# Graph attention: destinations in chunks with all heads inside, row norms within the aggregations, residuals kept in SBUF

## The edit

The first aggregation goes through three chunks of destinations, of 4, 3 and 3 tiles, with the four heads inside each, so that whole rows of a chunk are complete when its last head is. VectorE takes statistics of a head's rows as they are evicted, and norms the rows of a chunk between the steps of the next one (`RowNorm`); the last chunk's rows are normed behind the loop. The calculation of the bound for the next layer's f16 scale is put in the second group. The second aggregation does the same for its 5 chunks, with the rows normed two chunks later. The separate norm stages and their DRAM round trips are gone: the residual products go into `h1` and `rows` in SBUF, on VectorE instead of ScalarE, and `x` is loaded into `rows` during the turn. A scratch tile of `Maxima` has one buffer instead of two.

```diff
+def turn_pair_phase(nc, name, rows, blocks, ident, f_hi, f_lo, scale, after=None, load=None):
...
+                if load:
+                    sp.dma_start(load[0][:, :, :], load[1].rearrange("(t p) d -> p t d", p=P)).then_inc(load_s, 16)
+                if follower:
                     follower.sync_end(sp)
+                if load:
+                    sp.wait_ge(load_s, 16)
 
...
+class RowNorm:
...
+    def begin(self, v):
+        v.memset(self.eps[:, :], EPS).then_inc(self.stats_s, 1)
+        self.stats_n += 1
+
+    def piece_stats(self, v, t, k, row):
+        v.bn_stats(self.stats[:, t, k, :], row[:, k * self.piece:(k + 1) * self.piece]).then_inc(self.stats_s, 1)
+        self.stats_n += 1
+
+    def aggregate(self, v, t0, nt):
+        v.wait_ge(self.stats_s, self.stats_n)
+        for t in range(t0, t0 + nt):
+            v.bn_aggr(self.moments[:, t, :], self.stats[:, t, :, :].rearrange("p a b -> p (a b)"))\
+                .then_inc(self.moments_s, 1)
+
+    def deviation(self, act, t0, nt):
+
+        act.wait_ge(self.moments_s, t0 + nt)
+        act.activation(self.dev[:, t0:t0 + nt], self.moments[:, t0:t0 + nt, 1], ACT.Sqrt, bias=self.eps[:, 0:1])\
+            .then_inc(self.dev_s, 1)
+
+    def invert(self, v, t0, nt):
+        self.inv_n += 1
+        v.wait_ge(self.dev_s, self.inv_n)
+        v.reciprocal(self.inv[:, t0:t0 + nt], self.dev[:, t0:t0 + nt]).then_inc(self.inv_s, 1)
+
+    def step(self, v, t, k, y, gain, shift, sink, relu):
+
+        if k == 0:
+            v.wait_ge(self.inv_s, self.inv_n)
+            i = v.scalar_tensor_tensor(out=y, in0=y, scalar=self.moments[:, t, 0:1], in1=gain, op0=ALU.subtract, op1=ALU.mult)
+        else:
+            v.wait_ge(self.step_s, self.after[t, k - 1])
+            if k == 1:
+                i = v.scalar_tensor_tensor(out=y, in0=y, scalar=self.inv[:, t:t + 1], in1=shift, op0=ALU.mult, op1=ALU.add)
+            elif relu:
+                i = v.scalar_tensor_tensor(out=sink, in0=y, scalar=0.0, in1=sink, op0=ALU.max, op1=ALU.add)
+            else:
+                i = v.tensor_tensor(sink, sink, y, ALU.add)
+        if k == 2:
+            i.then_inc(self.tile_done, 1)
+        else:
+            i.then_inc(self.step_s, 1)
+            self.step_n += 1
+            self.after[t, k] = self.step_n
+
+
+def aggregate_norm_phase(nc, name, heads, c, cols, shift_dram, ctot_dram, xl, out, gain, shift_row, more, bound):
...
+        CHUNK, CW, RING = [(0, 4), (4, 3), (7, 3)], 4 * P, 6
+        S, G, wide = NT, len(CHUNK) * heads, heads * c
...
+        y = ph.sb("y", [P, 2, 4, wide])
...
+                for g, (ci, h) in enumerate(groups):
+                    t0, nt = CHUNK[ci]
+                    if g >= 2:
+
+                        sp.wait_ge(larger_s, (g - 1) * S)
+                    for k in range(2):
+                        sp.dma_start(shift[:, g % 2, k, 0:nt * P], shift_dram[k, h, t0 * P:(t0 + nt) * P].partition_broadcast(P))\
+                            .then_inc(shift_in[g % 2], 16)
+                    if h == 0:
+                        for s in range(S):
+                            if ci:
+
+                                sp.wait_ge(weight_s, (g - 1) * S + s + 1)
+                            sp.dma_start(counts[:, s, 0:nt * P], ctot_dram[s * P:(s + 1) * P, t0 * P:(t0 + nt) * P])\
+                                .then_inc(counts_in[s], 16)
+                    if g == 0:
+                        for k, a in enumerate((gain, shift_row, more)):
+                            sp.dma_start(vec[:, k, :], a.partition_broadcast(P)).then_inc(vec_in, 16)
...
+                    if ci >= 2 and h == 0:
+                        act.wait_ge(norm.tile_done, sum(n for _, n in CHUNK[:ci - 1]))
+                    for k in range(chunk(g)[1]):
+                        act.activation(y[:, ci % 2, k, h * c:(h + 1) * c], banks[:, bank(g, k), 0:c],
                                        ACT.Copy, scale=inverse[:, g % 2, k:k + 1]).then_inc(out_s, 1)
...
+                    if g and s == 5:
+                        finish(g - 1)
+                    if ci and h == 1 and s == 2:
+                        norm.deviation(act, *CHUNK[ci - 1])
                 finish(G - 1)
+                norm.deviation(act, *CHUNK[-1])
...
+                def head_stats(g, k):
+                    ci, h = groups[g]
+                    v.wait_ge(out_s, first_bank[g] + k + 1)
+                    norm.piece_stats(v, CHUNK[ci][0] + k, h, y[:, ci % 2, k, :])
+
+                def norm_step(ci, k, j):
+                    t = CHUNK[ci][0] + k
+                    norm.step(v, t, j, y[:, ci % 2, k, :], vec[:, 0, :], vec[:, 1, :], out[:, t, :], True)
+
+                def between(g, s):
+
+                    if g and s == 5:
+                        invert(g - 1)
+                    if g and 6 <= s < 6 + chunk(g - 1)[1]:
+                        head_stats(g - 1, s - 6)
+                    if (g, s) == (1, 0):
+                        find_bound(Steps(v, bound_s))
+                    for ci in range(len(CHUNK) - 1):
+                        after = (g - (ci + 1) * heads - 1) * S + s
+                        if after == 0:
+                            norm.aggregate(v, *CHUNK[ci])
+                        if after == 5:
+                            norm.invert(v, *CHUNK[ci])
+                        j, odd = divmod(after - 6, 2)
+                        if after >= 6 and not odd and j < 3 * CHUNK[ci][1]:
+                            norm_step(ci, j // 3, j % 3)
                 for n in range(len(steps) + 1):
                     if n < len(steps):
                         find_larger(n)
                     if n:
                         weigh(n - 1)
-                    if n > S and n % S == 5:
-                        invert(n // S - 1)
+                        between(*steps[n - 1])
                 invert(G - 1)
+                last = len(CHUNK) - 1
+                for k in range(CHUNK[last][1]):
+                    head_stats(G - 1, k)
+                norm.aggregate(v, *CHUNK[last])
+                norm.invert(v, *CHUNK[last])
+                for j in range(3):
+                    for k in range(CHUNK[last][1]):
+                        norm_step(last, k, j)
...
+                def tile_stats(g, k):
+                    v.wait_ge(out_s, 4 * g + 2 * k + 2)
+                    for piece in range(norm.pieces):
+                        norm.piece_stats(v, 2 * g + k, piece, y[:, g % 2, k, :])
+
+                def norm_step(g, k, j):
+                    t = 2 * g + k
+                    norm.step(v, t, j, y[:, g % 2, k, :], vec[:, 0, :], vec[:, 1, :], rows[:, t, :], False)
+
+                def between(i, s):
+
+                    if i == 1 and s == 0:
+                        v.wait_ge(vec_in, 48)
+                        v.tensor_tensor(vec[:, 1, :], vec[:, 1, :], vec[:, 2, :], ALU.add).then_inc(vec_made, 1)
+                    if i and s == 5:
+                        finish(i - 1)
+                    if i and s in (6, 7):
+                        tile_stats(i - 1, s - 6)
+                    if i and s == 8:
+                        norm.aggregate(v, 2 * (i - 1), 2)
+                    if i >= 2 and s == 1:
+                        norm.invert(v, 2 * (i - 2), 2)
+                    if i >= 2 and 2 <= s < 5:
+                        if i == 2 and s == 2:
+                            v.wait_ge(vec_made, 1)
+                        for k in range(2):
+                            norm_step(i - 2, k, s - 2)
                 for n in range(len(steps) + 2):
                     if n < len(steps):
                         find_larger(n)
...
                         second_part(n - 2)
                     if 0 < n <= len(steps):
                         weigh(n - 1)
-                    if n > NT and n % NT == 5:
-                        finish(n // NT - 1)
+                    if n < len(steps):
+                        between(*steps[n])
+                norm.invert(v, 2 * (NC - 2), 2)
+                for j in range(3):
+                    for k in range(2):
+                        norm_step(NC - 2, k, j)
                 finish(NC - 1)
+                for k in range(2):
+                    tile_stats(NC - 1, k)
+                norm.aggregate(v, 2 * (NC - 1), 2)
+                norm.invert(v, 2 * (NC - 1), 2)
+                for j in range(3):
+                    for k in range(2):
+                        norm_step(NC - 1, k, j)
...
-        jobs = [(by_block(g["Wr1"], j * pair, j * pair + pair), pair, "dram",
-                 lambda t, j=j: res1[t * P:(t + 1) * P, j * pair:j * pair + pair], wr_top[:, j:j + 1]) for j in range(2)]
+        jobs = [(by_block(g["Wr1"], j * pair, j * pair + pair), pair, "biased",
+                 lambda t, j=j: (h1[:, t, j * pair:j * pair + pair].rearrange("p (h w) -> p h w", h=1),
+                                 bias_r1[:, j * pair:j * pair + pair], 1), wr_top[:, j:j + 1]) for j in range(2)]
```

(107 more changed lines are left out.)

193 lines of the change are left out of this document (52 added, 141 removed).

## What the kernel has to compute

```python
def gat_conv(x, edge_index, W, a_src, a_dst, bias, heads, out_ch, concat):
    xl = (x @ W).reshape(n, heads, out_ch)
    e = leaky_relu(alpha_src[src] + alpha_dst[dst], 0.2)
    e = exp(e - segment_max(e, dst)[dst])
    s = segment_sum(e, dst)
    msg = xl[src] * (e / (s[dst] + 1e-16))[:, :, None]
    return segment_sum(msg, dst).reshape(...) + bias

h = gat_conv(x, ..., 4 heads of 256)            # 1250 x 1024
h1 = relu(layer_norm(h, g1, be1)) + (x @ Wr1 + br1)
h = gat_conv(h1, ..., 1 head of 768)            # 1250 x 768
h = layer_norm(h, g2, be2) + (h1 @ Wr2 + br2)   # the layer around it adds its input x
```

## Baseline

| | |
|---|---|
| median of 3 runs | 4773.24 us (4770.1 to 4776.22) |
| the profiled execution's own time | 4777.61 us |
| its span | 4776.0 us |
| TensorE busy | 4104.7 us (86%) |
| VectorE busy | 2328.1 us (49%) |
| ScalarE busy | 1154.0 us (24%) |
| GpSimd busy | 256.5 us (5%) |
| mean granted TensorE clock | 0.935 of full speed |

### Profiler output for the unedited kernel

One profiled execution on the slowest core, in us unless ns is written; L12 is line 12 of the kernel. 1 busy time (PEld: TensorE's weight loads), 2 busy tenths in 40 slices (PEclk: granted clock), 3 DMA queues, 4 the chain that ended last, 5 costly groups with the idle time before them and its releaser, 6 DMA issues. The chain is left out here.

```text
span 4776.0 us, 69972 instructions
## 1 busy us (share of the span) xinstructions
PE 4104.7 (86%) x26985; PEld 2731.2 (57%) x26985; DVE 2328.1 (49%) x4428; ACT 1154.0 (24%) x2197; POOL 256.5 (5%) x252
## 2 busy tenths in 40 slices
PE   3995999999994999999997996889378748879998
PEld 1663555555552555555554884458145437767777
DVE  7985333333335333333334444567723753357774
ACT  5551111111111111111111221224212301137772
POOL 0000000000000000000000000000200120012220
PEclk9997999999996999999998998999689859989999
DMA  3771112121211121111111102435232213233222
GB/s 99 137 159 53 53 52 53 53 53 53 53 43 63 47 53 54 52 52 53 53 33 37 40 20 91 139 114 162 84 108 71 84 69 112 93 72 85 68 46 89
DMA packets 323498, 347.43 MB, mean 73 GB/s; under 512 B 176755, under 2 KB 265787, under 8 KB 323054
## 3 DMA queue, kind: packets, MB, share of 16 engines
q1 hardware_dynamic: 187470, 251.53, 18.6%
q10 hardware_dynamic: 125584, 41.09, 4.0%
q0 software_dynamic: 10128, 50.35, 3.1%
HBM read 265.39 MB, written 77.37 MB: 72 GB/s over the span
## 5 line engine op out<-in xcount | busy, mean ns | idle before, releaser
L1018 PE MATMUL rgcn_sums<-rgcn_counts,x_part 128*128 128x512 f16 (+1 forms) x5760 | 1022.3, 339 | 5.1 <-issue 5.1
L1018 PEld LDWEIGHTS rgcn_sums<-rgcn_counts,x_part 128*128 128x128 f16 x5760 | 560.9, 98 | 458.4 <-issue 7.4
L990 PE MATMUL rgcn_prod<-w_hi,rgcn_m_hi 128*128 128x384 f16 x2160 | 705.4, 327 | 17.6 <-DVE rows L1093 17.6
L990 PE MATMUL rgcn_prod<-w_lo,rgcn_m_hi 128*128 128x384 f16 x2160 | 705.4, 327 | 0.0
L990 PE MATMUL rgcn_prod<-w_hi,rgcn_m_lo 128*128 128x384 f16 x2160 | 705.2, 326 | 0.0
L1048 ACT ACTIVATE rgcn_m_hi<-rgcn_mean 128x512 f16<-128x512 f32 (+1 forms) x324 | 173.0, 551 | 1724.1 <-DVE rgcn_mean L1082 1631.6
L1093 DVE SCALAR_TENSOR_TENSOR rows<-rgcn_prod,rgcn_unscale,rows 128x384 f32<-128x384 f32 x360 | 221.8, 617 | 567.3 <-PE rgcn_prod L990 567.2
L1082 DVE TENSOR_TENSOR rgcn_mean<-rgcn_sums,rgcn_inv 128x512 f32<-128x512 f32 (+1 forms) x288 | 161.0, 587 | 670.2 <-PE rgcn_sums L1018 660.2
L990 PEld LDWEIGHTS rgcn_prod<-w_hi,rgcn_m_hi 128*128 128x128 f16 x2160 | 211.7, 98 | 159.6 <-DVE rows L1093 19.2
L990 PEld LDWEIGHTS rgcn_prod<-w_hi,rgcn_m_lo 128*128 128x128 f16 x2160 | 211.7, 98 | 140.3 <-issue 1.0
L990 PEld LDWEIGHTS rgcn_prod<-w_lo,rgcn_m_hi 128*128 128x128 f16 x2160 | 211.6, 98 | 140.3 <-issue 0.8
(11 more groups left out here) (424 smaller groups left out, 6822.7 us busy)
## 6 DMA issues: line engine op xcount, KB each, us to landing
rgcn_counts<-edge_counts SPq DMA_DIRECT2D x320, 128.0 KB, 2.1
w_raw<-L_gnn_W POOLq DMA_DIRECT2D x16, 2304.0 KB, 9.4
edge_counts<-adj_stage ACTq DMA_DIRECT2D x80, 320.0 KB, 4.0
agg_counts<-all_counts SPq DMA_DIRECT2D x80, 320.0 KB, 3.0
proj_none<-no_edge SPq DMA_DIRECT2D x20, 640.0 KB, 4.8
experts_raw<-L_ffn_W SPq DMA_DIRECT2D x8, 1152.0 KB, 5.9
rgcn_counts<-edge_counts SPq DMA_DIRECT2D x160, 56.5 KB, 1.8
rgcn_inv<-inverse_degrees POOLq DMA_DIRECT2D x32, 256.0 KB, 3.4
```

What stands on the lines that cost most here:

```text
L990: last = pe.matmul(prod[h][:, 0:HD], a[k][:, f, at], b[w_k][:, f, half(h)], start=f == 0 and b is w_hi and a is m_hi, stop=f == KB - 1 and ...
L1018: last = pe.matmul(sums[f][:, 0:width(c)], part[:, s, f * P:(f + 1) * P], counts[:, s % CS, 0:width(c)], start=s == 0 and part is x_hi, st ...
```

## A guess before measuring

TensorE was taken to bound the aggregation in both layers and to stand still through the norm stages. The terms -57 - 60 + 9 + 3 - 6 + 2 = -109 us took 4773 to 4664 us, range 4640 to 4692.

## Measured

Faster: a run takes 1.8% less time than it did.

The kernel went from 4773.8 us (median of 4 runs) to 4688.9 us (4687.97 to 4690.51, 4 runs): a ratio of 0.9824, 95% interval 0.9812 to 0.9837, or 85 us less. Forecast were 4664 us, in a range of 4640 to 4692.

A forecast was written before the change was run, and what follows sets the result against it.

The forecast's parts named there:

- The tails: Work left behind the aggregations: 18 us after the first, 15 us after the second, so 57 and 60 us go.
- What moves into the loops: Statistics and norm passes inside the aggregations cost VectorE time: 9 us added for the first, 3 us for the second.
- the way to the other side: In-order VectorE starves TensorE through both aggregations, 80 steps at over twice 1.3 us: 115 us back, 4779 us; slower 0.02.
- 12 us for passes and 4 for the rest: First aggregation: VectorE falls short by 12 us over 21 passes, with statistics and inversions by 16.
- The ring of six: First aggregation: the ring gives back part of the 16 us shortfall, leaving 9 us added.
- VectorE's idle time: Second aggregation: its 8 tiles meet a VectorE with more idle time, so only 3 us are added.
- The residual stores: The stores go; ScalarE waited 32.9 us for them, mostly hidden by four product banks: 6 us off.
- The load of x and the new evictions: Loading x during the turn and VectorE's evictions beside its weight work add 2 us.

## Review

### Why the prediction was right in its direction and range, and too low by 25 us

Forecast were 4664 us and measured 4688.9, 3 us inside the slow end of the range.

**The outcome and its main cause.** The kernel became 85 us faster (4773.8 to 4688.9 us), because TensorE's two standstills between an aggregation and the next stage went from 75.8 to 16.9 us and from 85.9 to 27.7 us. More than half of that is not overlap. With all statistics and passes of the new kernel put behind the loops the time was 4719.4 us, 52 us less than the 4771.6 us of the kernel before beside it. And the old kernel with nothing but GpSimd's adds left out took 4726.2 us, 45 us less. So the largest single piece is that GpSimd no longer adds residuals while VectorE norms: VectorE stood for those adds, so that a pair of its passes took up to 4.49 us instead of 2.35. (That run leaves the adds' work out, while the new kernel does it in the evictions of the projections, which took no longer for it: 315.1 us together before, 314.8 after.) The 7 us between 45 and 52 stand in the first tail, 60.5 us in the one run and 53.6 in the other; the old one also held the calculation of the f16 bound, 4.7 us of VectorE. The other piece is the overlap, 31 us net: it takes 65.4 us out of the tails and adds 33.9 us to the aggregations.

**The tails: right.** The prediction put 18 and 15 us of work behind the aggregations and took 57 and 60 us off. Measured were 58.9 and 58.2 us off. In the first tail 9 passes took 10.8 us, where 10.6 were reckoned. The prediction took the old stages as found and did not ask why they were long; it lost nothing in the sum by that, since it took them off whole, but 44 of these 117 us go for a reason that it never mentions, GpSimd's adds.

**What moves into the loops: the step that failed, by its size.** The prediction added 9 us for the first aggregation and 3 us for the second. Measured: 22.8 us (176.0 to 198.8) and 10.4 us (100.8 to 111.2), 21 us too few of the 25 us that it missed. The mechanism was right: with the passes taken out of the loops both fell back to 175.4 and 100.1 us. It was also the way to the other side that the prediction had named, that VectorE would starve TensorE until its narrow steps took over 2.6 us each; measured were 1.85 us a step where passes stand. In the first aggregation three things were mis-sized:

- The shortfall of a whole group was never added up. VectorE needs 18.5 us for a group of three tiles with 5 passes and TensorE 13.1 us, so 5.4 us are missing. The 21 passes span 4.2 such groups: 5.4 times 4.2 are 22.7 us. The prediction counted 12 us for passes and 4 for the rest; the rest alone is about 2.5 us a group (1.0 statistics, 0.3 inverting, 1.2 waiting for ScalarE's evictions).
- The wait for ScalarE behind each inversion, 1.2 us of the 2.5, was missed. VectorE stood idle for ScalarE for 21 us in all inside this aggregation, 4.4 us of them at the two roots.
- The ring of six was credited with giving back 7 of 16 us. With a copy in place of the root, so without table loads, this aggregation took 194.3 us, 18.3 more than before and 4.4 less than those 22.7: so much, by this account, the ring and the groups without passes gave back. The two roots' table loads then add 4.5 us, which the prediction did not count. That 22.7 stands so near the measured 22.8 is chance: these two nearly cancel.

In the second aggregation the prediction counted on VectorE's idle time and left ScalarE's table loads out. Each root loads a table, and the exponentials behind it load theirs again: 2.9 us without weights. With a copy in place of the root the second aggregation took 104.0 us, 7.2 of the 10.4 us back, and the kernel 4673.4 us. So the passes alone cost 3.2 us, near the 3 of the sum, and the term that was missing is the loads. By the Trainium skill, page "ScalarE: Activation LUTs", section "What ACT_TABLE_LOAD costs", a load takes about 1283 ns for any set, and a drain of about 1380 ns comes with it; the trace agrees on the first with its 1.28 us, but not on the second: load, root, load and the next exponentials follow each other within 0.02 us, so that a root costs 2.9 us here.

**The residual stores: missed.** The prediction took 6 us off the projections for 32.9 us of ScalarE's waits. The projections went from 156.6 and 158.5 us to 157.4 and 157.4. In both kernels the 720 products of the first projection follow one another at 0.216 us, which makes some 155 us, so there was hardly anything to win: those waits had been hidden from TensorE nearly wholly. The wait of an engine off the path was priced, where the gaps between TensorE's own products would have shown next to nothing.

**The load of x and the new evictions: small as said.** 2 us were reckoned; the turn to the second projections took 81.4 us before and 81.1 after.

**Open.** How much of GpSimd's 45 us is passes held up and how much VectorE's waiting for its sums was not run apart, but the traces add up. Without the adds the 60 passes of the two stages were 33.3 us shorter (10.5 and 22.8), and the waits for GpSimd's sums, 4.6 and 5.4 us, were gone: 43.3 of the 44.1 us (15.3 and 28.8) by which the two standstills shrank. What the old stages would take with the adds done elsewhere, and not left out, was not run. Whether a pass placed elsewhere in the loop would cost less was not tried.

### What to carry to other kernels

Before work is moved under a busy engine, add up one whole period of the engine that takes it on, with its waits for the others, and compare that with the period of the bottleneck: here 18.5 against 13.1 us, times the 4.2 periods that it lasts, comes to 22.7 us where 18.3 were measured without the roots' table loads and 22.8 with them; the ring evened out a burst and gave back at most 4.4 us of the lasting shortfall. Ask of a slow stage why it is slow before it is hidden: 45 us, over half of what this change won, went in the old structure when one helper engine's adds beside VectorE were left out. And a function that needs its own table, put between the exponentials of a tight loop, costs what the slack at that place does not cover: nothing in the second aggregation without norm passes (100.1 us, 100.8 before), 7.2 us with them.

### What was not expected of the hardware

Passes of VectorE with two SBUF operands and GpSimd's adds of SBUF tiles take turns: each keeps its own speed once it runs (1.2 and 2.3 us for 128x1024 f32), and stands while the other does. So a pair of passes took 4.49 us instead of 2.35 (one of 3.35 us, one of 1.2), and adds 3.3 us, or 5.57 where three passes went ahead of one. The order is not simply first come, first served: that add was issued 0.11 us after the first of the three passes began, and still stood through the two behind it. In the second stage, at 128x768, the two alternate, one pass and one add to every 2.5 us (0.9 and 1.8 alone): 5.02 us a pair of passes instead of 1.81. Statistics, with one operand, kept their 0.33 us beside GpSimd's first adds, and these their 2.3 us.

The Trainium skill, page "SBUF — State Buffer", section "Who interferes with whom", says that a VectorE instruction with two SBUF inputs contends with a GpSimd instruction that reads SBUF, and that the port pair they share is an exclusive lock. The trace agrees: the two stood for one another as told above, the statistics with their one input did not, and every pass was fast (2.35 us a pair) once the adds were gone.
